# Moving the next item's head (layer norm, keys, first queries) into the running trip of a two-layer transformer kernel

## What was changed

The layer 0 head of item i+1 now stands inside trip i. A step name that ends in "+" belongs to the next item. In `BOTH`, `ln.0+` and `nx.0+` stand in the second third of the trip, `xt.0+` behind `ffo`, `prep0.0+` and `prep0.1+` between the last steps `st`, `kv+` behind `att`, and `vs+` and the first score step `sm.0.0.0+` behind the closing denominators. A trip now begins with `lt`. `FIRST` has the same steps for item 1. The orders and bank numbers of the other steps of all three lists are new as well, and some waits are added where a buffer is now written earlier.

```diff
 FIRST = steps("""
-    ln.0 nx.0 cut.0 xt.0:0 cut.2 kv:1 prep0.0:2 prep0.1:3 vs:4 prep0.2:5 null sm.0.0.0:6 sm.0.0.1:0 sm.0.1.0:1
...
-    st.0.15.1:4 st.0.14.2:1 av0.6.0:6 st.0.15.2:2 down:5 av0.6.1 av0.7.0:0 av0.7.1 den.3 denc
+    ln.0 nx.0 cut.0 xt.0:0 cut.2 kv:1 prep0.0:2 prep0.1:3 vs:4 sm.0.0.0:5 sm.0.0.1:4 sm.0.1.0:6 sm.0.0.2:3 prep0.2:5
...
+    st.0.14.0:0 st.0.15.0:6 st.0.14.1:4 st.0.15.1:2 st.0.14.2:5 st.0.15.2:6 av0.6.0:3 kv+:0 av0.6.1 av0.7.0:1
+    prep0.1+:5 av0.7.1 den.3 vs+:2 sm.0.0.0+:5 denc
...
 BOTH = steps("""
-    ln.0 nx.0 xt.0:6 lt:4 kv:5 gate.0:3 prep0.0:0 rt:2 vs:1 prep0.1:6 norm.0:4 norm.1:5 norm.2:3 norm.3:2 norm.4:0
-    up.0:1 out0.0 prep0.2:6 sm.0.0.0:4 sm.0.1.0:5 out0.1 norm.5:3 sm.0.0.1:2 sm.0.1.1:0 out0.2 norm.6:1 out0.3
...
-    st.0.13.2:1 tr.1:4 tr.2:6 av0.5.1 st.0.14.0:0 tr.3:2 st.0.15.0:3 st.0.14.1:1 st.0.15.1:4 att:6 st.0.14.2:5
-    st.0.15.2:0 proj:2 av0.6.0:3 av0.6.1 av0.7.0:1 av0.7.1 den.3 denc
+    lt:1 prep0.2:6 sm.0.1.0:0 prep0.3:4 sm.0.2.0:3 rt:2 sm.0.0.1:0 norm.0:1 norm.1:2 sm.0.0.2:4 norm.2:3 sm.0.1.1:5
+    sm.0.2.1:6 out0.0 norm.3:1 norm.4:4 out0.1 sm.0.1.2:5 out0.2 sm.0.2.2:0 sm.0.3.0:3 gate.0:6 sm.0.3.1:4 out0.3
...
+    sm.0.11.2:0 st.0.7.1:3 mt.1.1:1 av1.0.0:5 sm.1.2.0:0412 max.0.2 st.0.6.2:6 st.0.7.2:3 av1.0.1 mt.0.2:0
+    st.1.1.0:1634 av0.3.0:2 ln.0+ sm.1.2.1:0156 av0.3.1 nx.0+ prep0.7:3 st.1.1.1:2410 den.1 st.1.1.2:4265 sm.0.12.0:1
...
+    sm.0.15.2:0 av1.2.1 max.0.3 mt.0.3:0 st.1.3.0:5136 av0.5.1 st.1.3.1:4150 den.2 st.1.3.2:3426 ffo:1 xt.0+:0
+    st.0.12.0:3 st.0.13.0:5 av1.3.0:6 st.0.12.1:4 av1.3.1 st.0.13.1:3 st.0.12.2:4 tr.0:2 st.0.13.2:1 tr.1:6
+    st.0.14.0:0 tr.2:4 prep0.0+:5 st.0.15.0:0 st.0.14.1:4 st.0.15.1:3 tr.3:2 prep0.1+:1 st.0.14.2:5 st.0.15.2:3 att:6
+    kv+:0 av0.6.0:6 proj:3 av0.6.1 av0.7.0:1 den.3 av0.7.1 denc vs+:3 sm.0.0.0+:0
 """)
...
-    order = {(stp, 0): home for stp, home in FIRST.items()}
+    order = {(stp, 0 + ahead): home for (stp, ahead), home in FIRST.items()}
     for i in range(1, B):
-        order.update({(stp, i - (stp in LATE)): home for stp, home in BOTH.items()})
-    order.update({(stp, B - 1): home for stp, home in LAST.items()})
+        order.update({(stp, i + ahead - (stp in LATE)): home for (stp, ahead), home in BOTH.items() if i + ahead < B})
+    order.update({(stp, B - 1): home for (stp, _), home in LAST.items()})
...
+                    if layer == 0 and i >= 1:
+                        dve.wait_ge(flow.filled(i - 1, "xt", 0), nth(i - 1, "xt", 0))
+                    if layer == 0 and i >= 2:
+                        dve.wait_ge(flow.filled(i - 2, "xt", 1), nth(i - 2, "xt", 1))
...
                 elif kind == "vs":
+                    if i >= 1:
+                        dve.wait_ge(p_arg_made, count(i - 1, p_arg_made, NG))
...
                 elif kind == "tr":
                     n = stp[1]
+                    if n == 0 and i + 2 < B:
+                        dve.wait_ge(flow.filled(i + 2, "xt", 0), nth(i + 2, "xt", 0))
```

More of the change, by code:

```diff
@@ L83, in steps @@
 def steps(text):
-    words = [word.partition(":") for word in text.split()]
-    return {tuple(int(x) if x.isdigit() else x for x in name.split(".")): tuple(int(x) for x in home) for name, _, home in words}
-FIRST = steps("""
-    ln.0 nx.0 cut.0 xt.0:0 cut.2 kv:1 prep0.0:2 prep0.1:3 vs:4 prep0.2:5 null sm.0.0.0:6 sm.0.0.1:0 sm.0.1.0:1
[L91 to L102, removed]
-    st.0.15.1:4 st.0.14.2:1 av0.6.0:6 st.0.15.2:2 down:5 av0.6.1 av0.7.0:0 av0.7.1 den.3 denc
@@ new lines, in steps @@
+    order = {}
+    for word in text.split():
+        name, _, home = word.partition(":")
+        stp = tuple(int(x) if x.isdigit() else x for x in name.rstrip("+").split("."))
+        order[stp, name.endswith("+")] = tuple(int(x) for x in home)
+    return order
+FIRST = steps("""
+    ln.0 nx.0 cut.0 xt.0:0 cut.2 kv:1 prep0.0:2 prep0.1:3 vs:4 sm.0.0.0:5 sm.0.0.1:4 sm.0.1.0:6 sm.0.0.2:3 prep0.2:5
+    sm.0.1.1:4 prep0.3:0 sm.0.1.2:6 sm.0.2.0:5 sm.0.2.1:2 sm.0.3.0:6 sm.0.3.1:5 sm.0.2.2:4 sm.0.3.2:6 max.0.0
+    sm.0.4.0:5 mt.0.0:1 sm.0.5.0:2 cut.1 sm.0.4.1:3 sm.0.5.1:0 null st.0.0.0:2 st.0.1.0:5 st.0.0.1:1 st.0.1.1:3
+    sm.0.6.0:6 st.0.0.2:4 sm.0.6.1:0 st.0.1.2:3 sm.0.4.2:1 sm.0.7.0:4 st.0.2.0:5 sm.0.5.2:2 st.0.3.0:3 sm.0.7.1:6
+    sm.0.6.2:5 sm.0.7.2:1 st.0.2.1:4 prep0.4:2 max.0.1 gate.0:0 st.0.3.1:5 st.0.2.2:3 mt.0.1:6 cut.3 av0.0.0:4
+    st.0.3.2:3 prep0.5:1 av0.0.1 av0.1.0:2 sm.0.8.0:6 sm.0.8.1:5 up.0:0 av0.1.1 den.0 st.0.4.0:6 sm.0.9.0:1 st.0.5.0:5
+    sm.0.9.1:2 sm.0.8.2:0 st.0.4.1:6 st.0.5.1:4 st.0.4.2:1 sm.0.10.0:3 sm.0.9.2:6 st.0.5.2:5 st.0.6.0:2 sm.0.11.0:1
+    st.0.7.0:4 sm.0.10.1:0 prep0.6:2 st.0.6.1:3 st.0.7.1:5 av0.2.0:6 ln.0+ st.0.6.2:4 sm.0.10.2:0 st.0.7.2:2
+    sm.0.11.1:3 prep0.7:4 sm.0.11.2:5 max.0.2 gate.1:1 av0.2.1 sm.0.12.0:3 up.1:2 mt.0.2:0 av0.3.0:5 sm.0.13.0:4
+    sm.0.12.1:6 nx.0+ av0.3.1 den.1 sm.0.14.0:2 sm.0.15.0:4 sm.0.13.1:0 st.0.8.0:5 st.0.9.0:1 st.0.8.1:3 st.0.9.1:2
+    st.0.8.2:4 st.0.9.2:6 st.0.10.0:5 sm.0.12.2:0 st.0.11.0:3 sm.0.13.2:4 sm.0.14.1:2 gate.2:6 sm.0.15.1:0 sm.0.14.2:4
+    sm.0.15.2:3 max.0.3 st.0.10.1:5 st.0.11.1:1 st.0.10.2:2 st.0.11.2:6 up.2:1 xt.0+:2 av0.4.0:3 mt.0.3:5 down:1
+    av0.4.1 av0.5.0:4 den.2 st.0.12.0:3 st.0.13.0:0 st.0.12.1:6 st.0.13.1:2 st.0.12.2:3 st.0.13.2:5 prep0.0+:1 av0.5.1
+    st.0.14.0:0 st.0.15.0:6 st.0.14.1:4 st.0.15.1:2 st.0.14.2:5 st.0.15.2:6 av0.6.0:3 kv+:0 av0.6.1 av0.7.0:1
+    prep0.1+:5 av0.7.1 den.3 vs+:2 sm.0.0.0+:5 denc
@@ L104 @@
 """)
 BOTH = steps("""
-    ln.0 nx.0 xt.0:6 lt:4 kv:5 gate.0:3 prep0.0:0 rt:2 vs:1 prep0.1:6 norm.0:4 norm.1:5 norm.2:3 norm.3:2 norm.4:0
-    up.0:1 out0.0 prep0.2:6 sm.0.0.0:4 sm.0.1.0:5 out0.1 norm.5:3 sm.0.0.1:2 sm.0.1.1:0 out0.2 norm.6:1 out0.3
-    sm.0.2.0:6 out0.4 sm.0.2.1:4 sm.0.0.2:5 sm.0.3.0:3 sm.0.1.2:2 sm.0.3.1:0 out0.5 norm.7:1 out0.6 sm.0.2.2:6
-    sm.0.3.2:4 gate.1:5 prep0.3:3 max.0.0 up.1:2 sm.0.4.0:0 gate.2:1 mt.0.0:6 up.2:4 out0.7 sm.0.4.1:5 ln.1 sm.0.5.0:3
-    down:2 nx.1 sm.0.6.0:0 sm.0.7.0:1 st.0.0.0:6 st.0.1.0:4 st.0.0.1:5 st.0.1.1:3 st.0.0.2:6 st.0.1.2:2 sm.0.5.1:4
@@ L128 @@
-    st.0.15.2:0 proj:2 av0.6.0:3 av0.6.1 av0.7.0:1 av0.7.1 den.3 denc
+    lt:1 prep0.2:6 sm.0.1.0:0 prep0.3:4 sm.0.2.0:3 rt:2 sm.0.0.1:0 norm.0:1 norm.1:2 sm.0.0.2:4 norm.2:3 sm.0.1.1:5
+    sm.0.2.1:6 out0.0 norm.3:1 norm.4:4 out0.1 sm.0.1.2:5 out0.2 sm.0.2.2:0 sm.0.3.0:3 gate.0:6 sm.0.3.1:4 out0.3
+    sm.0.3.2:1 norm.5:2 max.0.0 out0.4 norm.6:5 up.0:0 mt.0.0:1 norm.7:4 out0.5 sm.0.4.0:6 out0.6 sm.0.5.0:3
+    sm.0.4.1:1 sm.0.4.2:2 sm.0.5.1:0 out0.7 gate.1:6 st.0.0.0:5 st.0.1.0:1 ln.1 up.1:4 st.0.0.1:5 st.0.1.1:6
@@ new lines @@
+    st.0.0.2:1 st.0.1.2:3 sm.0.6.0:6 nx.1 gate.2:0 st.0.2.0:4 sm.0.5.2:5 up.2:2 sm.0.6.1:1 xt.1:6 st.0.3.0:3
+    st.0.2.1:0 sm.0.7.0:5 st.0.3.1:4 prep0.4:2 sm.0.7.1:1 sm.0.6.2:3 prep1.0:04 v1:6 s1:5 sm.0.7.2:0 down:2 st.0.2.2:4
+    ex.0:3 sm.1.0.0:0651 ex.1:4 ex.2:2 av0.0.0:3 sm.1.0.1:0426 ex.3:5 av0.0.1 con.0:1 max.0.1 ex.4:4 sm.1.0.2:2503
+    ex.5:6 st.0.3.2:1 sm.0.8.0:5 ex.6:4 sm.0.8.1:0 mt.1.0:3 mt.0.1:6 sm.0.8.2:2 ex.7:1 sm.0.9.0:5 prep0.5:4 prep1.1:30
+    av0.1.0:5 sm.0.9.1:2 st.1.0.0:3416 av0.1.1 sm.1.1.0:0234 den.0 st.1.0.1:1056 con.1:2 st.0.4.0:3 sm.1.1.1:1540
@@ new lines @@
+    st.0.5.0:6 st.0.4.1:3 st.0.5.1:2 st.0.4.2:1 st.0.5.2:6 sm.0.10.0:2 prep0.6:3 st.1.0.2:5614 sm.0.11.0:2 st.0.6.0:0
+    sm.0.9.2:5 sm.0.10.1:3 sm.0.10.2:6 prep1.2:14 av0.2.0:2 sm.1.1.2:0135 av0.2.1 sm.0.11.1:4 st.0.7.0:6 st.0.6.1:2
+    sm.0.11.2:0 st.0.7.1:3 mt.1.1:1 av1.0.0:5 sm.1.2.0:0412 max.0.2 st.0.6.2:6 st.0.7.2:3 av1.0.1 mt.0.2:0
+    st.1.1.0:1634 av0.3.0:2 ln.0+ sm.1.2.1:0156 av0.3.1 nx.0+ prep0.7:3 st.1.1.1:2410 den.1 st.1.1.2:4265 sm.0.12.0:1
+    sm.0.13.0:3 st.0.8.0:4 sm.0.12.1:2 sm.1.2.2:1056 prep1.3:34 av1.1.0:1 mt.1.2:0 sm.0.12.2:6 st.0.9.0:5 av1.1.1
@@ new lines @@
+    sm.1.3.0:5304 st.0.8.1:2 st.0.9.1:6 st.0.8.2:1 st.0.9.2:2 st.0.10.0:6 sm.0.13.1:3 st.1.2.0:0125 sm.0.14.0:4
+    av0.4.0:6 sm.1.3.1:1304 st.0.11.0:2 av0.4.1 st.1.2.1:5321 sm.1.3.2:0654 st.0.10.1:3 st.0.11.1:2 st.0.10.2:1
+    sm.0.13.2:0 st.0.11.2:6 sm.0.15.0:2 st.1.2.2:3451 sm.0.14.1:6 mt.1.3:0 av0.5.0:2 sm.0.15.1:6 av1.2.0:4 sm.0.14.2:5
+    sm.0.15.2:0 av1.2.1 max.0.3 mt.0.3:0 st.1.3.0:5136 av0.5.1 st.1.3.1:4150 den.2 st.1.3.2:3426 ffo:1 xt.0+:0
+    st.0.12.0:3 st.0.13.0:5 av1.3.0:6 st.0.12.1:4 av1.3.1 st.0.13.1:3 st.0.12.2:4 tr.0:2 st.0.13.2:1 tr.1:6
@@ L129 @@
+    st.0.14.0:0 tr.2:4 prep0.0+:5 st.0.15.0:0 st.0.14.1:4 st.0.15.1:3 tr.3:2 prep0.1+:1 st.0.14.2:5 st.0.15.2:3 att:6
+    kv+:0 av0.6.0:6 proj:3 av0.6.1 av0.7.0:1 den.3 av0.7.1 denc vs+:3 sm.0.0.0+:0
 """)
 LAST = steps("""
-    lt:4 rt:3 norm.0:1 norm.1:2 norm.2:5 norm.3:6 norm.4:0 out0.0 norm.5:4 out0.1 norm.6:3 out0.2 norm.7:1 out0.3
-    out0.4 out0.5 out0.6 out0.7 ln.1 nx.1 xt.1:2 prep1.0:56 v1:0 s1:4 sm.1.0.0:3125 ex.0:6 ex.1:0 sm.1.0.1:4361 ex.2:0
+    lt:4 rt:3 norm.0:1 norm.1:2 norm.2:6 norm.3:5 norm.4:0 out0.0 norm.5:2 out0.1 norm.6:3 out0.2 norm.7:2 out0.3
@@ L135 @@
```

(28 more changed lines are left out.)

## The program it belongs to

```python
x = L0_attn_x                                   # 16 x 512 x 128
xn = _layernorm(x)
s = _L0_attn_ref(xn, Wq, Wkv, null_kv, Wout)    # 16 heads of 64, one shared key/value head, a null key, causal
g = _silu(_L0_ffn_ref(xn, w_gate, w_up, w_down))  # gated, 384 hidden, integer weights
x = x + s * g
xn = _layernorm(x)
s = _L1_attn_ref(xn, W_qkv, b_qkv, W_proj, b_proj)  # 16 heads of 8, causal
g = _silu(_L1_ffn_ref(xn, Win, bin_, W1, b1, W2, b2, Wout, bout))
x = x + s * g
```

## Where the time went without the edit

| | |
|---|---|
| time, median of 3 runs (lowest to highest) | 2248.67 us (2247.82 to 2249.0) |
| the profiled execution's own time | 2251.96 us |
| span of the profile | 2250.2 us |
| busy: PE (TensorE matmuls) | 2119.6 us, 94% |
| busy: DVE (VectorE) | 1659.5 us, 74% |
| busy: ACT (ScalarE) | 1238.0 us, 55% |
| busy: POOL (GpSimd) | 751.6 us, 33% |
| mean granted TensorE clock | 0.978 |

### Profiler output for the unedited kernel

How to read it: one execution, slowest core, us unless ns; L and a number is a source line. 1 busy time by engine, 2 the same in 40 slices (tenths; PEclk the granted TensorE clock), 3 DMA queues, 4 the chain that set the end, 5 groups by cost and what they waited for, 6 DMA issues and landing times.

```text
span 2250.2 us, 45604 instructions
## 1 busy us (share of the span) xinstructions
PE 2119.6 (94%) x15408; PEld 1390.5 (62%) x15408; DVE 1659.5 (74%) x6000; ACT 1238.0 (55%) x2562; POOL 751.6 (33%) x1068
## 2 busy tenths in 40 slices
PE   6999999999999999999999999999999999999967
PEld 4675756657566575755757566575755757566543
DVE  7596885958868596785958869597785968859554
ACT  2556464663746546465563746546365564646634
POOL 3523333342324423333333324423234233323400
PEclk9999999999999999999999999999999999999977
DMA  5131222203122031221203122031221213112000
GB/s 162 43 70 26 64 48 51 49 15 74 38 62 47 19 72 26 62 50 39 58 16 74 37 59 47 22 72 26 62 49 29 59 26 74 38 46 49 19 6 6
DMA packets 86024, 106.50 MB, mean 47 GB/s; under 512 B 13856, under 2 KB 44192, under 8 KB 85664
## 3 DMA queue, kind: packets, MB, share of 16 engines
q1 hardware_dynamic: 84176, 101.31, 18.6%
q10 hardware_dynamic: 1616, 2.28, 0.3%
HBM read 13.36 MB, written 4.19 MB: 8 GB/s over the span
## 4 chain that ended last, share of the span: by engine, by line
PE 64%; DVE 14%; issue 7%; ACT 5%; POOL 5%; SPq 3%; DMA 2%; DVEq 0%; POOLq 0%; ACTq 0%
PE bank L1050 9%; PE bank L1152 7%; PE bank L1002 7%; DVE bank L766 6%; PE bank L1003 5%; PE bank L967 5%; PE bank L980 4%; PE bank L896 3%; POOL key_sum L452 3%; PE bank L897 3%; PE bank L898 3%; DVE rowmax L766 2%; PE bank L1017 2%; DVE o L817 2%; SPq L391 2%
## 5 line engine op out<-in xcount | busy, mean ns | idle before, releaser
L766 DVE CUSTOM_DVE_ANT_0 bank<-bank,res,s_null 128x384 f32<-128x384 f32 (+3 forms) x1024 | 517.0, 557 | 85.7 <-PE bank L967 80.1
L766 DVE CUSTOM_DVE_ANT_0 bank<-bank,res 128x512 f32<-128x512 f32 (+3 forms) x1024 | 469.8, 525 | 41.5 <-PE bank L980 29.5
L439 POOL TENSOR_SCALAR_AFFINE_SELECT probs<-probs 128x256 f32<-128x256 f32 x512 | 199.0, 413 | 781.9 <-ACT probs L548 781.6
L548 ACT ACTIVATE probs<-bank 128x384 f32<-128x384 f32 (+1 forms) x768 | 372.9, 537 | 109.2 <-PE bank L1003 106.6
L560 ACT ACTIVATE probs<-bank 128x384 f32<-128x384 f32 (+1 forms) x768 | 338.6, 540 | 63.4 <-PE bank L1017 61.0
L1002 PE MATMUL bank<-q_two,k_lead 128*128 128x256 f32 (+2 forms) x1024 | 346.8, 354 | 15.0 <-DMA q_max<-max_t 10.3
L1050 PE MATMUL bank<-probs,v 128*64 128x512 f32 (+3 forms) x2048 | 321.1, 442 | 1.0 <-POOL probs L439 0.6
L1003 PE MATMUL bank<-q_max,k_rest 128*128 128x256 f32 (+2 forms) x1024 | 315.2, 325 | 0.0
L766 DVE DVE_READ_ACCUMULATOR2_ANT rowmax<- 128x1 f32 x2048 | 291.7, 142 | 0.0
L967 PE MATMUL bank<-k_lead,q_two 128*128 128x256 f32 (+2 forms) x1024 | 265.5, 347 | 7.7 <-issue 5.0
L452 POOL TENSOR_TENSOR key_sum<-key_sum,probs 128x512 f32<-128x512 f32 (+1 forms) x256 | 258.4, 1009 | 20.1
(11 more groups left out here) (147 smaller groups left out, 3151.4 us busy)
## 6 DMA issues: line engine op xcount, KB each, us to landing
q_two<-q_max SPq DMA_DIRECT2D x256, 128.0 KB, 2.3
q_two<-q_rest SPq DMA_DIRECT2D x256, 128.0 KB, 2.3
q_max<-q_max SPq DMA_DIRECT2D x128, 128.0 KB, 2.3
x_t<-x_dram SPq DMA_DIRECT2D x32, 256.0 KB, 3.1
q_max<-max_t SPq DMA_DIRECT2D x256, 4.0 KB
out<-x_t SPq DMA_DIRECT2D x16, 256.0 KB, 2.3
q_st<-max_t SPq DMA_DIRECT2D x128, 8.0 KB
probs<-stg_dram SPq DMA_DIRECT2D x1, 1536.0 KB, 12.3
```

The costliest lines, as they stand in the source:

```text
L439: last = nc.gpsimd.affine_select(pr[:, j], pr[:, j], [[0, 2], [1, P]], ALU.is_ge, 0.0, base=0, channel_multiplier=-1)
L548: nc.scalar.activation(probs[0][:, h % GH, a:b], ps[:, 0:b - a], ACT.Exp, scale=float(D0) ** -0.5).then_inc(drained(stp), 1)
L766: last = v.tensor_tensor_reduce(ps[:, at:at + w], ps[:, at:at + w], R("maskq")[:, T - w:T], 1.0, s_null[:, h, qb:qb + 1] if layer == 0 els ...
```

## Forecast, written ahead of the run

PE was taken to starve at each of 15 seams on the next item's serial head. From 2249 us, 53 us of covered waits came off and 15 us were given back: 2211, taken as 2212 us, between 2190 and 2242.

## Measured

The kernel now needs 1.0% less time.

The changed kernel takes 2226.64 us (2225.92 to 2229.87, four runs), the kernel before 2248.24 us in the same comparison: 21.6 us less, ratio 0.990 with a 95% interval of 0.9888 to 0.9912. The forecast was 2212 us, between 2190 and 2242.

A forecast was written before the change was run, and what follows sets the result against it.

The forecast's parts named there:

- the covered waits: At the seams between trips: PE's waits for normalised rows (1.20 us), cut transpose (1.46) and first queries (0.94) get covered.
- the ceiling: At the 15 seams between trips: at most 3.56 us of idle PE each, 53 us in all, can be won.
- the give-back: At each seam: about 1 us is lost again, 15 us in all, to POOL and a wait after the denominators.
- a shorter wait behind the denominators: After the closing denominators: PE's wait shrinks but remains, sharing with POOL the 1 us a seam given back.
- VectorE relieved behind the head: In the stretch behind the head: VectorE, busy 14.53 of 15 us, gets less work; no gain in us stated.
- The rival: Throughout the trip: moved head pieces delay the closing denominators, new waits open; 29 us slower, 2278 us; slower given 0.10.

## Afterwards

### Why the prediction was right, and where it was not

**The direction was right; by the traces more than half of the gain came from terms that the forecast didn't have.** The forecast was 2212 us, faster, because PE starved at the seam between trips while the next item's head ran as one serial chain. The kernel got faster, to 2226.6 from 2248.2 us, a gain of 21.6 us against the 36.7 forecast. That the time fell inside the range of 2190 to 2242 us is in part luck: the one term that the sum had, the covered waits, measured some 9 us, which alone would have made about 2239, and two terms that it didn't have made the rest.

**The main cause of the gain is TensorE's granted clock.** Before the change nine of the 15 trips lost clock: in the heads that were read it stood at 0.58 to 0.79 of full speed over 8 us, that is, for part of the time at 1.2 instead of 2.4 GHz, behind waits of 1.20 and 1.47 us. Such a trip took 136.3 us (median), one at full clock 134.2; after the change all 15 trips kept full clock, in a second trace 14 of 15. With every step left in its old place and PE given useless products in just these two waits, all trips kept a clock of 1.00 as well, and the kernel went from 2248.1 to 2236.4 us. That puts the clock's share at 11.7 us (8 to 17 by the interval), about half of the gain; the trips of the two traces put it at some 15 of 29 us. The prediction took one head, whose clock happened to be 1.00, for all 15, and didn't ask what the mean clock of 0.978 in the profile's table was made of.

**The mis-sized term is the covered wait.** The prediction set 3.56 us of idle PE a seam as the ceiling, 53 us in 15 seams, and let 1 us a seam be given back. The ceiling was too high: it was read from one head, the worst of the six at full clock; the other five were idle for 2.6 us, which makes 39 us in 15 seams. And more stayed behind: after the change 2.1 us of a seam are still idle. At full clock a trip went from 134.2 to 133.6 us: 0.6 us won of the 2.6 a seam that were forecast. Over a whole trip at full clock PE's idle time fell by 1.4 us (134.18 - 129.65 = 4.5 before, 133.54 - 130.39 = 3.15 after) while its busy time for the same products rose by 0.7; why it rose is open.

**A third, smaller part came from the new orders.** Between 105 and 2010 us PE waited 8.6 us for DMA copies of the row maxima before the change and 0.3 us after it. The kernels in the old orders all have this wait, also with the head moved (7.0 us), and with the new orders and the head put back it was 0.2 us. Its longer cases, with some late first queries, are worth about 6 us by the trips, an estimate. The forecast had no term for it.

**Where the rest went: into another chain at the same seam.** The prediction placed the give-back with POOL at the trip's end and with a shorter wait behind the denominators. The second place was right. POOL wasn't it: PE waited 0.6 us in all for the key sums after the change. Nor was VectorE relieved behind the head, as the forecast had it: it is busy 14.46 of 15 us there, before 14.53. The head used to cover the closing denominators' own chain, from their transpose over reciprocals and copies to the normalisation. With only the head moved and the other orders left alone, PE waited for that chain instead, between 105 and 2010 us 22.9 and 16.5 us in place of 22.0 and 16.9 for the head; most trips lost clock again, some 29 us of other new waits came up, and the kernel took 2307.7 us. The change's own orders put queries and scores of the next item there, and still PE waits 23.8 us on VectorE's row maxima. With one score step moved to an idle bank these fell to 3.6 us, 25.2 us of waits for the reciprocals and their copies took their place, and the time stayed (2229.2 against 2229.6 us). So the chain behind the closing denominators, most of it VectorE's, holds that head, not the banks. With the normalising product at the chain's end cut to one column the kernel took 2217.7 us, some 9 us less, so VectorE's load counts too; the waits for the row maxima, which stand ahead of that product, stayed at 23.8 us.

**The rival.** The forecast's way to be slower was that the moved head delays the closing denominators and the new weave opens waits. For the kernel as changed it didn't happen. New waits do open when the parts are taken singly, each placed by hand: the kernel took 2307.7 us with the moved head alone, and 2375.0 us with the new orders and the head put back. The covered waits were won only with both together. How much a carefully placed order without the moved head could reach was not tried.

### What to carry to other kernels

Before pricing an idle gap of TensorE, cut the trace into equal trips and read the gap and the granted clock in each: the seam priced here was the worst of six at full clock, and in nine others waits of the same length cost some 1.6 us more in the products behind them. A head that is moved out of a seam was also cover for whatever else ends there, so look for the chain that takes its place, and move both or give it other cover. If waits change their name and the time stays, as with the bank here, the cause lies one step further up the chain.

### What the hardware showed that was not expected

TensorE's granted clock fell to its lower level, 1.2 GHz, behind waits as short as 1.20 and 1.47 us with 1.1 us of transposes between them, in nine of 15 seams of the kernel before; in the other six the same waits left it at 2.4 GHz, and no run here shows what decides between them. Filling the waits with products kept it at 2.4 GHz in all 15 trips. With the other bank in the changed kernel, whose longest waits in a head shown above are 0.9 and 1.2 us, it fell in 4 of 15 trips. The mean clock and the time of one and the same kernel go together: in seven runs of the kernel before on one chip, 2241.7 us came with 0.982 and 2253.4 us with 0.977. The Trainium skill, "TensorE: Matmul & The Clock Gate", section "A second HAM failure mode: psum-queue depth-cycling", says of another kernel that short idle times of TensorE between groups of matmuls made the clock swing between its two levels. The trace agrees: in the heads that lost clock it stood at 0.58 to 0.79 of full speed over 8 us, behind idle times of 1.20 and 1.47 us.
